# Split weight formations over three PSUM banks, and another order of TensorE's and ScalarE's work around them

## The edit

Each formation becomes two calls, `form_whole` (the fp32 product, needing only the loaded `w1` and a free bank) and `form_high` (needing the rounded `w1_hi`), over three banks. `form_whole` of 0 to 2 comes early, formation 6 comes ahead of the far products, 7 stays behind them. The counts of warming matmuls change from 12, 3, 5 to 3, 0, 8. On ScalarE the rounding of matrix 2 moves up and the second `w1_lo` moves down, and the table load comes before the last `w1_lo`. The loads of `b2` are issued before that of `w2`.

```diff
--- before.py
+++ after.py
@@ -272,14 +272,14 @@
 
         XT, PAU, FOLD, AU, BETA, DCOL, MIXW, ZT = (0, 1), (2, 3), 3, (4, 5), 6, 4, 0, 1
         AHAT, UHAT, Y = (7, 1), 6, (4, 5, 6, 7)
-        LOW = (3, 2)
+        LOW = (3, 2, 0)
         Z1T, MISC, Y2 = (0, 6), 7, (6, 7)
         LAST = (0, 1, 2, 3)
         PENULT = (6, 5)
 
         RING = (2, 3, 4, 5, 0, 1)
         SPLIT = 3
-        WARM = (7, 1, 2, 12, 3, 5)
+        WARM = (7, 1, 2, 3, 0, 8)
 
         ROUTED = 3
         SECONDS = {3: (0,), 4: (1, 2), 5: (3,), 6: (4,), 7: (5,)}
@@ -357,12 +357,12 @@
                 sp.wait_ge(x_in[i], 16)
             for e in range(NE // 2):
                 sp.dma_start(w1_s[:, 2 * e:2 * e + 2, :], w1[:, 2 * e:2 * e + 2, :]).then_inc(w1_in[e], 16)
-            sp.dma_start(w2_s[:], w2).then_inc(w2_in, 16)
             sp.wait_ge(fills, 6)
             for j in range(TT):
                 for n in range(3):
                     sp.dma_start(b2_blocks[(n * TT + j) * NE:(n * TT + j + 1) * NE, tile_cols(j)],
                                  b2).then_inc(b2_in, 16)
+            sp.dma_start(w2_s[:], w2).then_inc(w2_in, 16)
 
             sp.wait_ge(fin_done, PT)
             sp.dma_start(out[pair_cols(0), :].rearrange(by_tile, p=P), fin[:, tiles(0), :]).then_inc(out_done, 16)
@@ -480,25 +480,25 @@
 
             def w1_low(e):
                 act.wait_ge(lo_ready, e + 1)
-                act.activation(w1_lo[:, e, :], bank[:, LOW[e % 2], :], ACT.Identity).then_inc(lo_done, 1)
+                act.activation(w1_lo[:, e, :], bank[:, LOW[e % len(LOW)], :], ACT.Identity).then_inc(lo_done, 1)
 
             w1_high(0)
             w1_high(1)
+            w1_high(2)
             act.wait_ge(nb_done, 1)
             for j in range(TT):
                 act.activation(Z[:, j, :], X[:, j, :], ACT.Identity, bias=nb[:, j:j + 1],
                                scale=rs[:, 0, 0, j:j + 1]).then_inc(r0_done, 1)
             w1_low(0)
-            w1_high(2)
             act.wait_ge(s_done, 1)
             act.activation(near[:].rearrange("p r (c l) -> p r l c", l=L), S[:, 0:2, :, :],
                            ACT.Identity).then_inc(near_done, 1)
-            w1_low(1)
             act.wait_ge(zT_ready, 1)
             act.wait_ge(dcol_done, 1)
             act.activation(skipT[:], bank[:, ZT, :], ACT.Identity, bias=dcol[:, 1:2],
                            scale=dcol[:, 0:1]).then_inc(skip_done, 1)
             w1_high(3)
+            w1_low(1)
             w1_low(2)
             w1_high(4)
             w1_low(3)
@@ -508,8 +508,8 @@
             w1_low(5)
             w1_high(7)
             w1_low(6)
+            act.preload_act_table_set("silu_and_others")
             w1_low(7)
-            act.preload_act_table_set("silu_and_others")
             act.wait_ge(b2_in, 16 * 3 * TT)
             act.activation(b2_parts[:], b2_blocks[:], ACT.Identity).then_inc(b2_round, 1)
 
@@ -996,24 +996,34 @@
             last.then_inc(dcol_ready, 1)
 
 
-            def form_low(e):
-                to = bank[:, LOW[e % 2], :]
+            def form_whole(e):
+
+                pe.wait_ge(w1_in[e // 2], 16)
+                if e >= len(LOW):
+                    pe.wait_ge(lo_done, e - len(LOW) + 1)
+                pe.matmul(bank[:, LOW[e % len(LOW)], :], ident, w1_s[:, e, :], start=True, stop=False)
+
+            def form_high(e):
+
                 pe.wait_ge(w1_round, e + 1)
-                if e >= 2:
-                    pe.wait_ge(lo_done, e - 1)
-                pe.matmul(to, ident, w1_s[:, e, :], start=True, stop=False)
-                pe.matmul(to, minus[:], w1_hi[:, e, :], start=False, stop=True).then_inc(lo_ready, 1)
-
+                pe.matmul(bank[:, LOW[e % len(LOW)], :], minus[:], w1_hi[:, e, :], start=False,
+                          stop=True).then_inc(lo_ready, 1)
+
+            form_whole(0)
+            form_whole(1)
             keep_warm(WARM[3], AU[1])
             pe.wait_ge(minus_done, 1)
-            form_low(0)
-            form_low(1)
+            pe.wait_ge(mix_done, 2)
+            form_whole(2)
+            form_high(0)
+            form_high(1)
+            form_high(2)
             pe.wait_ge(dcol_done, 1)
             for j in range(TT):
                 pe.wait_ge(r0_done, j + 1)
                 last = pe.transpose(bank[:, ZT, tile_cols(j)], Z[:, j, :], ident)
             last.then_inc(zT_ready, 1)
-            form_low(2)
+            form_whole(3)
             pe.wait_ge(skip_done, 1)
             pe.wait_ge(mix_done, 2)
             for j in range(TT):
@@ -1026,10 +1036,11 @@
             for r in range(2):
                 for j in range(TT):
                     add_state(j, near[:, r, :], r, False)
-            form_low(3)
-            form_low(4)
-            form_low(5)
-            keep_warm(WARM[4], Z1T[0])
+            form_high(3)
+            for e in (4, 5, 6):
+                form_whole(e)
+                form_high(e)
+            keep_warm(WARM[4], AHAT[0])
             for n, m in enumerate((m1, m2)):
                 pe.wait_ge(far_done, n + 1)
                 for r in range(2):
@@ -1037,8 +1048,8 @@
                         last = add_state(j, m[:, r, :, :].rearrange("p c l -> p (c l)"), 2 if m is m2 and r == 0 else r, m is m2 and r == 1)
                         if m is m2 and r == 1 and j % PT == PT - 1:
                             last.then_inc(y_done, 1)
-            form_low(6)
-            form_low(7)
+            form_whole(7)
+            form_high(7)
             keep_warm(WARM[5], ZT)
 
             def turn_z1(i):
```

## The computation

```
x = x + _layernorm(_L0_attn_ref(_layernorm(x), ...))     # scan part, T 512, D 128, 32 states
    a, u   = gamma * tanh(xn @ Wa.T + b), xn @ WB.T + b
    a_hat  = fft(a) * sigmoid(2 (1 - |fft(a)|));  u_hat = fft(u)
    h      = real(ifft(scan(h = a_hat h + u_hat)))
    y      = h @ WC.T + WC_b + D_skip * residual
x = x + _layernorm(_L0_ffn_ref(_layernorm(x), ...))      # 8 experts, top 2
    t      = x * rsqrt(mean(x*x) + EPS) * norm_scale
    for each expert: h = swiglu(t @ w1 + b1); acc += w_e * (h @ w2 + b2)
```

## Baseline

| | before |
|---|---|
| median of 3 runs, us | 81.28 (80.16 to 81.38) |
| the profiled execution's own time, us | 80.09 |
| its span, slowest core, us | 78.3 (cores 75.9 to 78.3) |
| granted clock of the cores | 0.968 to 0.995 |
| TensorE busy over the span | 69.2 us (88%) |
| ScalarE busy | 46.8 us (60%) |
| VectorE busy | 56.2 us (72%) |

### One profiled run, no edit

One profiled execution on the slowest core, in us unless ns is written; L12 is line 12 of the kernel. 1 busy time (PEld: TensorE's weight loads), 2 busy tenths in 40 slices (PEclk: granted clock), 3 DMA queues, 4 the chain that ended last, 5 costly groups with the idle time before them and its releaser, 6 DMA issues.

```text
span 78.3 us, 1387 instructions; the slowest of 8 cores (75.9 to 78.3 us)
## 1 busy us (share of the span) xinstructions
PE 69.2 (88%) x450; PEld 52.4 (67%) x450; DVE 56.2 (72%) x236; ACT 46.8 (60%) x96; POOL 12.1 (15%) x29
## 2 busy tenths in 40 slices
PE   6999999898999993699999999999999999999300
PEld 2286773455634630499999979879889898899200
DVE  0074757999893565480799999999907959799970
ACT  3433779999388069259897994580192854900330
POOL 5153700000100063030242300000000000000340
PEclk9999999999999999956999999999999999999998
DMA  0669899993000000000000000000000000000004
GB/s 0 186 105 234 113 283 306 368 378 107 0 0 0 0 0 0 0 4 0 8 0 0 0 0 0 4 0 8 0 0 0 0 0 0 0 0 0 0 7 128
DMA packets 2454, 4.38 MB, mean 56 GB/s; under 512 B 304, under 2 KB 1680, under 8 KB 2320
## 3 DMA queue, kind: packets, MB, share of 16 engines
q1 hardware_dynamic: 2160, 4.14, 18.9%
q10 hardware_dynamic: 288, 0.17, 0.7%
HBM read 4.05 MB, written 0.26 MB: 55 GB/s over the span
## 4 chain that ended last, share of the span: by engine, by line
PE 71%; ACT 18%; issue 2%; DVE 2%; POOLq 1%; POOL 1%; DVEq 1%; ACTq 0%
PE bank L1086 17%; PE bank L1057 11%; PE bank L1060 11%; PE bank L1058 10%; PE bank L941 6%; PE bank L1004 5%; ACT w_lo L483 3%; PE bank L1023 2%; ACT w_hi L479 2%; ACT Z L489 2%; ACT L512 2%; ACT L455 2%; PE bank L1020 1%; PE bank L947 1%; PE bank L1117 1%
## 5 line engine op out<-in xcount | busy, mean ns | idle before, releaser
L532 ACT ACTIVATE glu<-bank,b1g 128x256 f32<-128x256 f32 (+1 forms) x22 | 11.9, 581 | 11.6 <-PE bank L1060 11.4
L1057 PE MATMUL bank<-tT_hi,w_hi 128*128 128x256 f32 (+1 forms) x44 | 15.9, 361 | 0.6 <-ACT tT_hi L521 0.6
L1060 PE MATMUL bank<-tT_lo,w_hi 128*128 128x256 f32 (+1 forms) x44 | 15.5, 352 | 0.0
L1086 PEld LDWEIGHTS bank<-w_s,lin 128*128 128x128 f32 x128 | 14.9, 192 | 0.8 <-issue 0.4
L1058 PE MATMUL bank<-tT_hi,w_lo 128*128 128x256 f32 (+1 forms) x44 | 15.3, 347 | 0.0
L1086 PE MATMUL bank<-w_s,lin 128*128 128x128 f32 x128 | 15.2, 275 | 0.0
L533 ACT ACTIVATE lin<-bank,b1l 128x256 f32<-128x256 f32 (+1 forms) x22 | 12.0, 580 | 0.6 <-PE bank L1060 0.5
L386 POOL TENSOR_TENSOR rs<-var,half 128x2 f32<-128x2 f32 x8 | 5.7, 712 | 41.3 <-DVE var L917 30.3
L810 DVE SCALAR_TENSOR_TENSOR lin<-glu,lin 128x512 f32<-128x512 f32 (+1 forms) x12 | 10.4, 870 | 0.4
L1057 PEld LDWEIGHTS bank<-tT_hi,w_hi 128*128 128x128 f32 x44 | 9.1, 207 | 1.4 <-ACT tT_hi L521 0.8
L941 PE MATMUL bank<-const-bfloat16-1.0 128*128 128x512 bf16 x30 | 9.2, 447 | 0.8 <-PEq L1170 0.8
(11 more groups left out here) (161 smaller groups left out, 87.1 us busy)
## 6 DMA issues: line engine op xcount, KB each, us to landing
w_s<-in_w SPq DMA_DIRECT2D x4, 512.0 KB, 9.5
w_s<-in_w SPq DMA_DIRECT2D x1, 1024.0 KB, 11.3
third_s<-in_third SPq DMA_DIRECT2D x1, 348.0 KB, 3.8
X<-in_x SPq DMA_DIRECT2D x2, 128.0 KB, 2.9
b_blocks<-in_b SPq DMA_DIRECT2D x12, 4.0 KB
second_s<-in_second SPq DMA_DIRECT2D x1, 128.0 KB, 2.7
out<-fin SPq DMA_DIRECT2D x1, 128.0 KB, 1.9
first_s<-in_first ACTq DMA_DIRECT2D x1, 99.0 KB, 2.8
```

Of the source, the lines that this page charges most:

```text
L532: return act.activation(dst, src, ACT.Silu, bias=b1g[:, e, h:h + 1], scale=ALPHA)
L1057: pe.matmul(dst, w1_hi[:, e, c], tT_hi[:, t], start=True, stop=False)
L1060: return pe.matmul(dst, w1_hi[:, e, c], tT_lo[:, t], start=False, stop=True)
L1086: last = pe.matmul(to, lin[:, e, h, tile_cols(j)], w2_s[:, e, h * D:(h + 1) * D], start=(h == 0), stop=(h == HB - 1))
```

## Measured

Run time went down by 3.4%.

| | before | after |
|---|---|---|
| median, us | 81.25 (80.16 to 81.38, 5 runs) | 77.80 (77.42 to 82.57, 5 runs) |
| ratio | 1 | 0.9662 [0.9619, 0.9704] |
| the profiled execution's own time, us | 80.09 | 77.42 |
| its span, slowest core, us | 78.3 | 75.6 |
| mean of the spans of the 8 cores, us | 77.55 | 74.18 |

What follows compares the result with a forecast made beforehand. It took a chain to bound the kernel between scan and experts, then full TensorE from about 32 to 72 us. Terms 1.7 + 1.3 = 3.0 us, with clock loss 2.5 to 3 us, gave 78.3 us, range 76.6 to 80.0.

Steps and rivals of the forecast that it cites:

- the far products 1.3 us earlier: On TensorE before the norms: first half at about 23.6 us, second at 24.1 us, so y and norm chain 1.3 us earlier.
- the table load's new place: On ScalarE: load before the last w1_lo, while ScalarE waits for TensorE, lets its Z1 tile start beside VectorE's, about 1.7 us.
- a lower clock behind idle time at 15 to 18 us: On TensorE: fewer warming matmuls may lower the clock, stretching formations by 1 to 2 us; 1 us of slack absorbs part.
- formations that waited for banks and roundings: On TensorE: these held the far products to 25.06 us, though the last far term was ready at 24.12 us.
- the forecast of 3.0 us: On the path to the experts: 1.7 us from ScalarE's Z1 tile plus 1.3 us from the far products.

## Looking back

### Why the prediction came out near the time, and where its steps were wrong

The forecast was 78.3 us, and 77.8 us were measured (81.25 before, ratio 0.9662). The sum came near, in part by luck: it credited one term to the wrong piece of the change, it expected the far products 1.3 us earlier on a core that then lost 0.45 us there, and it had no term for a clock gain of 1.4 us. On the core that ended last the second and third errors all but cancelled.

**The main cause.** ScalarE held back one of the two Z1 tiles that the experts' input needs: before, its tile started 1.60 us after VectorE's on every core, after it starts with it on every core. That is the one term that all cores have, and the largest part of the 2.7 us by which the slowest core's span fell (78.3 to 75.6 us). The prediction said 1.7 us, and that held (it set 31.11 us from the chain of waits against 29.42 us from the timeline; the timeline alone has 31.02 and so 1.60). It gave the whole of it to the table load's new place, and there it was wrong: formation 6, moved ahead of the far products, did the larger part (1.0 us, as the last of the next three measurements shows). With the load alone moved in the kernel before, the tiles were still 0.99 us apart (0.6 us gained; kernel's time ratio 0.990 [0.985, 0.995]); with the load put back alone in the new kernel they were 0.52 us apart (1.1 us gained), and with formation 6 alone put back behind the far products 0.99 us. A load costs nothing only where its engine waits. With two formations behind the far products ScalarE's wait comes before the seventh w1_lo (the rounding of formation 6), and the load behind it is exposed; with one, the load falls into the wait before the last w1_lo, and ScalarE then has 0.8 us to spare ahead of its tile.

The Trainium skill (ScalarE: Activation LUTs, "What ACT_TABLE_LOAD costs") gives some 1283 ns for the load, and every load in these traces took 1.28 us. It adds a drain of about 1380 ns to each switch; here the next operation of ScalarE began 0.01 to 0.02 us after the load's end (load 26.64 to 27.92 us, rounding at 27.94 us) and the load itself 0.02 us after the operation before it, so the measurement decides and a switch cost 1.3 us.

**The far products 1.3 us earlier.** Before, they began 0.86 us after the last far term was ready; the prediction had them wait for that term only. On six of the eight cores that is what happened: they begin 0.44 to 0.47 us ahead of that term, a gain of 1.3 us (1.1 us against the late core of before). On core 6 they begin 0.37 us behind it, a gain of 0.5 us. The step failed on core 5, the slowest, where they came 1.32 us after the term, later than before. The first two fp32 products now stand in TensorE's list ahead of the warming matmuls, and on that core TensorE waited 1.74 us for the first block of w1. Behind this wait its granted clock was 0.59 on average from 13 to 17 us, and the formations never caught up. The wait alone is not enough: core 0 waited 1.67 us, kept its clock of 1.00 and lost nothing, and core 6 waited 2.49 us, kept its clock and began 0.37 us behind the term. The prediction had named this risk, a lower clock behind idle time at 15 to 18 us that stretches the formations by 1 to 2 us, but took it to cost little, and saw no wait for w1. With those two products put behind ten warming matmuls no core waited for w1, and the far products began between 0.46 us ahead of and 0.04 us behind the last term on all cores; its four executions took 75.7 to 78.2 us beside 77.4 to 77.9 us, so a gain in time is not shown.

The prediction also read the cause of the late far products too narrowly, as formations that waited for banks and roundings. Before, TensorE came to three warming matmuls directly in front of the far products at 24.24 us, when the last far term (24.12 us) was already there, and from them to the far products at 24.99 us. These three are gone in the new kernel, and by that timeline they are an estimated 0.75 of the 1.3 us; the kernel before without them alone was not run.

**The clock.** The prediction allowed for a clock that falls and costs 1 to 2 us. It did not see what there was to win: before, six of the eight cores ran the first expert layers at a clock of 0.51 to 0.73, after TensorE had stood idle 2.05 us in the 6 us before them; after, with 1.1 us of idle time there, none did. That stretch, to the end of the experts, took 40.3 to 40.7 us on those six cores, 39.1 to 39.3 us on the others and on all cores after: 1.1 to 1.5 us, 1.4 on most. The Trainium skill (TensorE: Matmul & The Clock Gate, "What's actually happening") names two levels, 1.2 and 2.4 GHz; the trace agrees, with 0.21 us for one product of 256 columns in the one stretch and 0.12 us in the other. With four more warming matmuls and nothing else in the kernel before, one core of eight fell in the profiled execution (three or four, by their mean clocks, in each of three others), and the kernel took 80.19 us beside 80.80. In the new kernel both ScalarE's earlier tile and three more warming matmuls shorten the idle time; which of them keeps the clock up was not separated.

**Why 4.3 us on a core make 2.7 us of the kernel.** On a typical core the three terms add up to 1.3 + 1.6 + 1.4 = 4.3 us, and the mean of the eight spans fell by 3.4 us. The metric is the slowest core. Some cores run late from the start, in the kernel before as after: their last far term is ready at 25.7 us where others have it at 23 to 24.7 us (core 4 before, core 1 after). Most of that is TensorE itself between about 6 and 11 us. From its first product with `wabc` to its first with `uT` core 4 before took 5.12 us and core 5 took 3.46 us, which is 1.66 of the 1.74 us by which core 4's last far term is later; the same four products with `uT` took 1.06 us there and 0.61 us on core 5. Core 1 after took 5.13 us where core 0 took 3.46 us; its second half of x was also later, at 5.59 us against 4.63 us. The products are slower by about as much as at the lower clock (0.21 against 0.12 us), yet the clock column reads 1.00 there on both cores, so what slows them is open. Core 4 before had kept its clock, so it had nothing to win there: far products 1.1 us, ScalarE 1.6 us, and its span of 78.1 us compares with 75.5 us of the late core after. Core 5 after set the span of 75.6 us from the other side: against core 1 before (78.3 us) it won 1.6 us on ScalarE and 1.4 us by the clock, and lost 0.45 us at the far products. Both give about 2.6 us; the forecast of 3.0 us, worked out from core 1 alone, came near for reasons that were half its own; the other half was luck.

**Three banks and split formations.** With formation 6 back behind the far products these still began 0.45 us ahead of the last term on seven cores, with 1.08 us of TensorE's time to spare on one looked at. So the place of formation 6 acts on ScalarE and not on the far products. Apart from the three warming matmuls taken out in front of them (0.75 us by the timeline), what moved the far products is the split, the third bank, the nine fewer warming matmuls further up, or several of these; none was tried alone. Nor was the order of the loads of b2 and w2: in no trace here does an engine wait for either.

### What to carry to other kernels

When the slowest of several cores is the metric, read each term on every core before adding it: the one that ends last may have none of it. A table load is free only inside a wait of its own engine, so look for that wait first, and for what decides where in the list it falls. A product put early because it "needs only loaded data" puts its whole engine behind that load: five of eight cores waited here, and on one the clock fell with it. Constants multiplied to fill time can themselves stand in the way: look for them in front of the work that is late.

### What the runs showed of the hardware that was not expected

The idle time of TensorE summed over the 6 us before the experts does not order the profiled executions by whether the clock fell there: 2.05 us in the kernel before, 6 cores of 8; 1.44 us with the load alone moved, 5; 1.39 us with four more warming matmuls, 1; 1.8 to 2.0 us in the new kernel with three fewer, 1; 1.4 to 1.5 us in the new kernel with the load put back, none; 1.1 to 1.3 us in the new kernel, none. What decides is open.

The first block of w1 reached the cores at different times in one execution: the first product on it began at 10.25 us on core 7 and at 13.08 us on core 6, where TensorE had waited 2.5 us. Cores of one execution that run the same program began the far products up to 2.6 us apart. Late cores of that kind stand in the executions of both kernels, with the same early products up to 1.7 times as long as on the others.
